# Experts chosen and scattered earlier, and the last batch's expert work placed between its sorted tiles

### Which function is being tuned?

```python
def _L0_ffn_ref(x, Wsh_up, Wsh_down, Wrt_up, Wrt_down, W_router):
    xt = x.reshape(B * S, H)                       # 2048 tokens x 256
    sh_mid = gelu(einsum('th,ehd->ted', xt, Wsh_up))         # 2 shared experts, D = 128
    shared_out = einsum('ted,edh->th', sh_mid, Wsh_down)
    probs = softmax(xt @ W_router)                            # 16 routed experts
    top_v, top_i = top_k(probs, 2)
    gate = sum(one_hot(top_i, 16) * top_v[..., None], axis=1)
    rt_mid = gelu(einsum('th,ehd->ted', xt, Wrt_up))
    routed_out = einsum('ted,edh->th', rt_mid * gate[:, :, None], Wrt_down)
    return shared_out + routed_out
x = x + latent_attention(layernorm(x))
x = x + _L0_ffn_ref(layernorm(x))
x = x + block_attention(layernorm(x))
x = x + _L0_ffn_ref(layernorm(x))
```

### What was edited?

In the latent attention the first half's choice and rank come one step earlier and its sort two steps earlier, and its first 4 of 16 puts are placed ahead of attention's last scale on GpSimd, 6 more ahead of batch 3's reciprocal root and 6 behind it. The last batch's turn, route, shared experts, and the second half's choice, rank and sort are placed between the first layer's sorted tiles; they use the PSUM pair pQ there. In the second expert layer the same work is put in another order, all of it still ahead of the tiles. In this cut, lines left out are banks passed by batch, and the same `between` hook in the other two engines' tile loops.

```diff
-            def tensor_tiles(self, pe):
+            def tensor_tiles(self, pe, between={}):
...
                     down(t)
+                    if t in between:
+                        between[t]()
...
+            def vector_mark(self, dve, link, u):
+                pr, mk, top8, find = self.pr, self.mk, self.top8, self.find
                 for i in range(self.HALF):
...
-            def gpsimd_put(self, pool, u):
+            def gpsimd_put(self, pool, u, tiles=None):
                 pool.wait_ge(self.s_index, u + 1)
-                for i in range(self.HALF):
+                for i in range(self.HALF) if tiles is None else tiles:
                     for s in range(2):
...
-            f.banks(pT=pT, pU=pL, pD=pP, pSU=pT, pSD=pT, pR=(bk[0], bk[0], bk[0], bk[2]), pS=(bk[0], bk[3]))
+            late = (pT, pT, pT, pQ)
+            f.banks(pT=pT, pU=pL, pD=pP, pH=late, pSU=late, pSD=late, pR=(bk[0], bk[0], bk[0], bk[2]), pS=(bk[0], bk[3]))
...
+                        if s == 14:
+                            pe.wait_ge(f.s_sadd, NT)
+                            f.tensor_rank(pe, 0)
                         if 2 <= s < NTILE + 2:
                             turn(s - 2)
                             value(s - 2)
...
                                 pe.wait_ge(f.s_raw, 1)
                             open_turn(s // NT + 1)
                             open_query(s // NT + 1)
-                        if s in (8, 12):
-                            pe.wait_ge(s_qs, 3 * DC)
-                            if s == 12:
-                                pe.wait_ge(f.s_sadd, NT)
-                            f.tensor_turn(pe, s // 4 - 2)
-                            f.tensor_route(pe, s // 4 - 2)
-                        if s == 11:
-                            pe.wait_ge(s_qs, 4 * DC)
+                        if s in (8, 11):
+                            pe.wait_ge(s_qs, (3 if s == 8 else B) * DC)
+                            f.tensor_turn(pe, 0 if s == 8 else 1)
+                            f.tensor_route(pe, 0 if s == 8 else 1)
+                        if s == 12:
+                            pe.wait_ge(f.s_raw, 2)
                             f.tensor_shared_up(pe, 0)
                             f.tensor_shared_down(pe, 0)
-                        if s == 13:
-                            pe.wait_ge(f.s_raw, 2)
+                        if s == 15:
+                            pe.wait_ge(f.s_index, 1)
                             f.tensor_shared_up(pe, 1)
                             f.tensor_shared_down(pe, 1)
-                        if s == 15:
+                        if s == 17:
                             pe.wait_ge(f.s_sadd, 2 * NT)
-                            f.tensor_rank(pe, 0)
-                    pe.wait_ge(f.s_index, 1)
-                    f.tensor_turn(pe, 2)
-                    f.tensor_route(pe, 2)
+                            f.tensor_turn(pe, 2)
+                            f.tensor_route(pe, 2)
                     pe.wait_ge(f.s_raw, 3)
                     f.tensor_shared_up(pe, 2)
                     f.tensor_shared_down(pe, 2)
                     pe.wait_ge(f.s_sadd, 3 * NT)
-                    f.tensor_turn(pe, 3)
                     pe.wait_ge(s_xo, NTILE)
-                    f.tensor_route(pe, 3)
-                    f.tensor_shared_up(pe, 3)
-                    f.tensor_rank(pe, 1)
-                    f.tensor_shared_down(pe, 3)
-                    pe.wait_ge(f.s_sadd, 4 * NT)
-                    f.tensor_tiles(pe)
+
+                    def last_shared_up():
+                        pe.wait_ge(f.s_raw, 4)
+                        f.tensor_shared_up(pe, 3)
+
+                    def last_rank():
+                        pe.wait_ge(f.s_smid, B * E_SH)
+                        f.tensor_rank(pe, 1)
+
+                    def last_shared_down():
+                        pe.wait_ge(f.s_index, 2)
+                        f.tensor_shared_down(pe, 3)
+
+                    f.tensor_tiles(pe, {2: lambda: f.tensor_turn(pe, 3), 5: lambda: f.tensor_route(pe, 3),
+                                        10: last_shared_up, 16: last_rank, 21: last_shared_down})
...
+                        if s == 13:
+                            f.scalar_exp(act, 0)
...
-                        if s in (8, 12):
-                            f.scalar_keep(act, s // 4 - 2)
-                        if s in (11, 13):
-                            f.scalar_shared(act, s // 2 - 5)
-                        if s == 14:
-                            f.scalar_exp(act, 0)
-                    f.scalar_keep(act, 2)
+                        if s in (8, 11):
+                            f.scalar_keep(act, 0 if s == 8 else 1)
+                        if s in (12, 15):
+                            f.scalar_shared(act, s // 3 - 4)
+                        if s == 17:
+                            f.scalar_keep(act, 2)
                     f.scalar_shared(act, 2)
-                    f.scalar_keep(act, 3)
-                    f.scalar_exp(act, 1)
-                    f.scalar_shared(act, 3)
-                    f.scalar_tiles(act)
+                    f.scalar_tiles(act, {4: lambda: f.scalar_keep(act, 3), 9: lambda: f.scalar_exp(act, 1),
+                                         13: lambda: f.scalar_shared(act, 3)})
...
-                        if s in (12, 14):
-                            f.vector_shared(dve, s // 2 - 6)
+                        if s in (13, 16):
+                            f.vector_shared(dve, s // 3 - 4)
...
-                        if s in (9, 13):
-                            f.vector_raw(dve, s // 4 - 2)
+                        if s in (9, 12):
+                            f.vector_raw(dve, s // 3 - 3)
+                        if s == 12:
+                            f.vector_spread_logits(dve, link, 0)
                         if s == 13:
-                            f.vector_spread_logits(dve, link, 0)
+                            f.vector_choose(dve, link, 0)
+                            f.vector_mark(dve, link, 0)
                         if s == 14:
-                            f.vector_choose(dve, link, 0)
-                        if s == 16:
                             f.vector_sort(dve, link, 0)
                     dve.wait_ge(s_xo, NTILE)
                     f.vector_spread(dve, link, 3)
                     f.vector_raw(dve, 2)
-                    f.vector_normal(dve, 3)
                     f.vector_shared(dve, 2)
-                    f.vector_raw(dve, 3)
-                    f.vector_spread_logits(dve, link, 1)
-                    f.vector_choose(dve, link, 1)
-                    f.vector_sort(dve, link, 1)
-                    f.vector_shared(dve, 3)
-                    f.vector_tiles(dve)
+
+                    def last_logits():
+                        f.vector_raw(dve, 3)
+                        f.vector_spread_logits(dve, link, 1)
+
+                    f.vector_tiles(dve, {2: lambda: f.vector_normal(dve, 3), 8: last_logits,
+                                         11: lambda: f.vector_choose(dve, link, 1), 13: lambda: f.vector_mark(dve, link, 1),
+                                         18: lambda: f.vector_sort(dve, link, 1), 23: lambda: f.vector_shared(dve, 3)})
                     f.vector_weigh(dve)
...
+                        if s == 15:
+                            pool.wait_ge(d_fill, 16 * 16)
+                            f.gpsimd_put(pool, 0, range(0, 2))
                         if s:
                             scale(s - 1)
-                    pool.wait_ge(d_fill, 16 * 16)
-                    f.gpsimd_put(pool, 0)
+                    f.gpsimd_put(pool, 0, range(2, 5))
                     f.gpsimd_root(pool, 3)
+                    f.gpsimd_put(pool, 0, range(5, f.HALF))
                     f.gpsimd_put(pool, 1)
...
-                    for b in range(B):
+                    def enter(b):
                         if b:
                             pe.wait_ge(f.s_hTs, b * DC)
                         f.tensor_turn(pe, b)
-                        if b >= 2:
-                            pe.wait_ge(f.s_raw, b - 1)
+                        if b == 2:
+                            pe.wait_ge(f.s_index, 1)
+                        if b == 3:
+                            pe.wait_ge(f.s_raw, 2)
                         f.tensor_route(pe, b)
-                    f.tensor_shared_up(pe, 0)
-                    pe.wait_ge(f.s_raw, 3)
+
+                    def shared_up(b):
+                        if b:
+                            pe.wait_ge(f.s_smid, b * E_SH)
+                        f.tensor_shared_up(pe, b)
+
+                    def shared_down(b):
+                        if b:
+                            pe.wait_ge(f.s_sadd, b * NT)
+                        f.tensor_shared_down(pe, b)
+
+                    enter(0)
+                    enter(1)
+                    shared_up(0)
+                    pe.wait_ge(f.s_raw, 1)
                     f.tensor_rank(pe, 0)
```

(77 more changed lines are left out.)

### What did one profiled run look like?

One profiled execution on the slowest core, in us unless ns is written; L12 is line 12 of the kernel. 1 busy time (PEld: TensorE's weight loads), 2 busy tenths in 40 slices (PEclk: granted clock), 3 DMA queues, 4 the chain that ended last, 5 costly groups with the idle time before them and its releaser, 6 DMA issues. The chain is left out here.

```text
span 1264.7 us, 21454 instructions
## 1 busy us (share of the span) xinstructions
PE 972.2 (77%) x6296; PEld 698.1 (55%) x6296; DVE 807.7 (64%) x3760; ACT 634.2 (50%) x1331; POOL 404.8 (32%) x512
## 2 busy tenths in 40 slices
PE   3578867799047789888889888898898885598980
PEld 2356655688025465565556555665566653467870
DVE  2899973534365586677786877868768663553342
ACT  2445442387014365664666656757557563123860
POOL 1444326324632110241411412414115032227044
PEclk9788988799566698998989989989899898578995
DMA  8800001577300000000000000000000000416854
GB/s 261 242 1 2 1 2 62 167 249 231 100 11 0 1 1 1 2 1 2 1 2 1 2 3 2 2 1 1 1 1 2 1 1 1 144 36 229 284 175 133
DMA packets 70650, 74.55 MB, mean 59 GB/s; under 512 B 6905, under 2 KB 66434, under 8 KB 70530
## 3 DMA queue, kind: packets, MB, share of 16 engines
q1 hardware_dynamic: 64386, 56.33, 13.8%
q0 software_dynamic: 6144, 16.79, 4.2%
HBM read 38.23 MB, written 34.87 MB: 58 GB/s over the span
## 5 line engine op out<-in xcount | busy, mean ns | idle before, releaser
L1797 DVE TENSOR_REDUCE b_negmax<-b_bank 128x1 f32<-128x384 f32 (+3 forms) x384 | 227.7, 598 | 157.5 <-PE b_bank L1462 152.0
L1669 ACT ACTIVATE b_PT<-b_bank 128x512 f32<-128x512 f32 x320 | 189.0, 599 | 145.4 <-PE b_bank L1493 140.2
L1460 PE MATMUL b_bank<-b_KT,b_QT 128*128 128x128 f32 (+3 forms) x512 | 192.2, 417 | 35.7 <-ACT b_QT L1653 16.7
L1489 PE MATMUL b_bank<-b_QT,b_KT 128*128 128x512 f32 (+3 forms) x512 | 160.1, 375 | 0.4 <-ACT b_PT L1669 0.4
L1907 POOL TENSOR_TENSOR b_rot<-b_rotA,b_rotB 128x256 f32<-128x256 f32 x32 | 23.3, 729 | 351.3 <-DVE b_rotB L1734 345.2
L1460 PEld LDWEIGHTS b_bank<-b_KT,b_QT 128*128 128x128 f32 x512 | 94.8, 206 | 55.6 <-DVE b_negmax L1797 22.5
L1437 PE MATMUL b_bank<-b_identr,b_rows 128*128 128x128 f32 x512 | 93.4, 313 | 35.9 <-DVE b_rows L1785 34.1
L507 DVE COPY f_w_now<-f_w 128x512 f32 x124 | 54.5, 440 | 87.5 <-PE f_bank L355 41.8
L1437 PEld LDWEIGHTS b_bank<-b_identr,b_rows 128*128 128x128 f32 x512 | 78.5, 221 | 44.3 <-DVE b_rows L1785 21.7
L1927 POOL TENSOR_TENSOR b_rms<-b_ms,minus_half 128x16 f32<-128x16 f32 x32 | 92.4, 2901 | 27.7 <-DVE b_ms L1850 27.7
L1489 PEld LDWEIGHTS b_bank<-b_QT,b_KT 128*128 128x128 f32 x512 | 89.3, 204 | 21.6 <-issue 16.2
(11 more groups left out here) (272 smaller groups left out, 2116.5 us busy)
## 6 DMA issues: line engine op xcount, KB each, us to landing
f_xs<-sorted_x SPq DMA_DIRECT2D x28, 512.0 KB, 7.8
sorted_y<-f_xs SPq DMA_DIRECT2D x28, 512.0 KB, 7.4
sorted_x<-zeros SPq DMA_DIRECT2D x14, 512.0 KB, 6.1
f_w<-in_L_ffn_Wrt_up_dram SPq DMA_DIRECT2D x32, 128.0 KB, 2.8
f_w<-in_L_ffn_Wrt_down_dram SPq DMA_DIRECT2D x32, 128.0 KB, 2.9
x<-ttn_a_hidden_states_dram SPq DMA_DIRECT2D x4, 512.0 KB, 5.4
out_dram<-x SPq DMA_DIRECT2D x4, 512.0 KB, 4.6
f_xs<-sorted_x SPq DMA_DIRECT2D x4, 384.0 KB, 9.5
```

The lines of the kernel that those rows point to most:

```text
L1460: pe.matmul(o[:, k, :], QT[:, p, i * P:wd], KT[:, 2 * p + a, 0:wd], start=(k == 0), stop=True, skip_group_check=True)
L1489: pe.matmul(o, K[:, 2 * q + a, j * P:(j + 1) * P], Q[:, q, j * P:T], start=(len(at) == 1), stop=True, skip_group_check=True)
L1669: act.activation(PT[:, r0:r0 + len(heads), c0:c0 + wd], bank[:, sbank[(N2 * p + n) % 2], 0:wd * len(heads)].rearrange("p (h w) -> p h w", ...
L1797: dve.tensor_reduce(negmax[:, p % 2, i, heads[0]:heads[0] + len(heads)], bank[:, rbank[use % 2], 0:wd * len(heads)].rearrange("p (h w) -> ...
```

### What were the times without the change?

| | |
|---|---|
| time, median of 3 runs (lowest to highest) | 1270.98 us (1264.89 to 1271.35) |
| the profiled execution: time, span | 1266.43 us, 1264.7 us |
| PE (TensorE matmul) busy | 972.2 us, 77% |
| DVE (VectorE) busy | 807.7 us, 64% |
| ACT (ScalarE) busy | 634.2 us, 50% |
| POOL (GpSimd) busy | 404.8 us, 32% |
| put, L547, 64 transfers | 64.3 us busy, 1004 ns each |
| get of the first halves, L558, 32 transfers | 31.5 us busy, 985 ns each |
| mean granted TensorE clock | 0.87 |

### Faster or slower?

The edit cost 0.99% of the run time.

The changed kernel takes 1280.76 us (median of 4 runs, 1280.04 to 1281.66); the kernel before, run beside it, 1268.28 us (median of 4). The ratio is 1.0099, 95% interval 1.0065 to 1.0134: slower.

What follows compares the result with a forecast made beforehand. Both expert stages were taken to end in 62 sorted TensorE tiles, bounded by when these start and what delays them. The sum, -6 +4 and a microsecond or two either way in attention, gave about 1268 us, 8 in 10 between 1256 and 1278.

Steps and rivals of the forecast that it cites:

- Tile 0 some 21 us earlier, at about 222 us, because the last six puts wait for the root of batch 3: First expert stage: tile 0 starts at about 222 us instead of 243.5, some 21 us earlier, after six late puts.
- The second half's index hangs on the tiles; TensorE waits at tile 31: First stage: second half's index at about 256 us instead of 240.5, tile 31 at 283; first half's tiles out near 270.
- The tiles end at 318 to 320, perhaps 4 us lost: First expert stage: 31 more tiles end at 318 to 320 us, against 314.5 before; nothing gained, perhaps 4 us lost.
- 6 us gained in the second stage, since TensorE's own work becomes the limit and two batches' turns and routes run at the higher clock: Second expert stage: index about 12 us earlier, TensorE's reordered work limits, tiles start at about 1148 us, 6 us gained.
- The strongest way to slower, 1278 us: hand-overs that stall the tiles, and later puts: First expert stage: inserted pieces stall the tiles at each hand-over, second half's puts come later still: 1278 us; slower 0.24.

### Why was the prediction wrong?

I expected 1268 us (1256 to 1278): nothing gained, perhaps 4 us lost, in the first expert stage, and 6 us gained in the second. It took 1280.76 us, ratio 1.0099.

**The main cause** is the placing of the last batch's work and of the second half's choice, rank and sort between the first stage's sorted tiles. With that work put back ahead of the tiles and the rest of the change kept, the kernel took 1265.36 us, 0.9953 of the kernel before, and the first stage ended at 342.2 us instead of 360.5. With attention's last steps as before, the same placing moved that end from 342.7 to 359.1. Busy time of the changed kernel's tiles, first the whole stretch, then piece by piece (PE, PEld, DVE, ACT, POOL, granted clock, DMA share, GB/s):

```profile
228.00:330.50 102.50, 89.61 (x553) 76.33 (x553) 37.75 (x117) 63.35 (x192) 29.84 (x30) 0.90 0.55 182
...
228.00:234.50 6.50, 6.44 (x25) 5.48 (x26) 0.58 (x2) 2.75 (x8) 0.00 (x0) 0.50 1.09 349
234.50:247.00 12.50, 12.00 (x91) 10.77 (x89) 4.22 (x11) 8.89 (x25) 0.00 (x0) 1.00 0.24 77
267.35:272.00 4.65, 4.65 (x18) 4.08 (x19) 1.17 (x3) 1.72 (x6) 3.74 (x4) 0.50 0.32 113
272.00:285.60 13.60, 13.34 (x86) 11.58 (x85) 5.46 (x13) 8.25 (x26) 10.00 (x11) 1.00 0.28 98
290.40:296.40 6.00, 6.00 (x25) 5.33 (x26) 0.85 (x2) 2.72 (x8) 0.00 (x0) 0.54 1.04 340
296.40:308.00 11.60, 11.60 (x87) 10.60 (x86) 4.27 (x10) 9.81 (x33) 0.00 (x0) 1.00 1.09 371
```

The tiles take 102.5 us where they took 70.7 with the work ahead of them. TensorE is busy for 89.61 us instead of 70.06 and idle for 12.9 instead of 0.6. The inserted matmuls are 10.6 us of the busy time (1.04 turn, 1.85 route, 3.60 up, 0.5 rank, 3.62 down). The 12.3 us more of idle time are 4.7 behind the sort, 4.7 for the second half's fetch at tile 31, 1.9 behind the choice's exponential, and small waits. The other 8.9 us of busy time go with the clock: behind the three standstills (4.2 us for the fetch ahead of tile 0, 4.7 behind the sort, 4.7 at tile 31) it was granted 0.50, 0.50 and 0.54, the lower of its two levels, 1.2 of 2.4 GHz, for stretches of 6.5, 4.7 and 6.0 us (17.2 us in all, about half of it lost), and then 1.00 again. The Trainium skill, "TensorE: Matmul & The Clock Gate", section "HAM oscillation — how this bites in real kernels", says that waits for DMA between groups of matmuls throttle the clock and the next group then starts at half rate; the trace agrees, with 0.50 to 0.54 behind each of the three, of which one was a wait for VectorE and not for a transfer. Ahead of the tiles the same work delayed them by 14.0 us (228.0 to 242.0). So 14 us were saved at the start and 31.8 paid inside: 17.8 us, close to the 18.3 by which the end moved. This split is read from the trace. One part of it a run took away: with the sort in six pieces (and the index's pieces moved to the front) the low clock behind the sort was gone, and the last tile ended 2.0 us earlier than with the sort in one.

Step by step:

- *Tile 0 some 21 us earlier, at about 222 us, because the last six puts wait for the root of batch 3.* The mechanism was right, the time off by 6 us: 228.0. I allowed attention's last steps a microsecond or two; they ended 8 us later (211.3 instead of 203.4 us), and the last six puts went on at 215.1 where I had about 206: the shared experts of batch 1, now in a later step, kept TensorE waiting 5.6 us for ScalarE, and batch 2's turn and route went ahead of the last projection. Putting those steps back did not bring the 6 us: with them alone as before, all 16 puts stood behind one another again, tile 0 came at 226.9 and the kernel took 1282.89 us. A kernel with the split puts and an attention that ends on time was not run.
- *The second half's index hangs on the tiles; TensorE waits at tile 31.* Right in kind: the index came at 264.3 us, 36.3 us after tile 0 (forecast 34), but TensorE waited there 4.7 us and not 13, since the first half's tiles ran out at 285.7 and not near 270. With the index's pieces moved to the front that wait was gone, and the first stage ended at 355.7, 4.8 us earlier; the same order made the wait behind the choice longer, so what the index alone cost stays open.
- *The tiles end at 318 to 320, perhaps 4 us lost.* This is the term that failed: they ended at 330.5, and the stage lost 16.7. About 6 us of that miss are tile 0's later start, from the step above. The rest is the tiles' own stretch, 102.5 us where I had 96 to 98. Its idle time is in sum what I forecast (12.9 us; 13 at tile 31 alone), so the excess is in the busy time: I priced the inserted TensorE work, but put the low clock behind each standstill at nothing, and it was 8.9 us. I also charged TensorE nothing for VectorE's sort, which stopped it for 4.7 us because tile 19's weights are copied behind it. With the sort cut into six pieces between six weight copies it still cost 4.9 us, without the low clock behind it.
- *6 us gained in the second stage, since TensorE's own work becomes the limit and two batches' turns and routes run at the higher clock.* Right in kind, and somewhat more: 8.9 us in the trace, and with the new order of this stage alone the kernel took 1265.42 us, 0.9943 of before. 5.6 us are tile 0's earlier start, which is the 6 that I forecast; the other 3.3, which I had not, are the tiles: 69.8 us at a granted clock of 1.00 instead of 73.2 at 0.96 behind the old wait for the fetch.
- *The strongest way to slower, 1278 us: hand-overs that stall the tiles, and later puts.* That is what happened (the second half's first put at 264.6 us instead of 240.8), by more than I had allowed; I gave slower a chance of 0.24.

### What carries over to other kernels?

Before placing work into a loop, look at what idles in that loop: between these tiles TensorE was busy for 70.06 of 70.7 us and VectorE had 0.67 us between two weight copies, in a tile of 1.1, so inserted work was paid in full, with a low clock after each standstill, while ahead of the loop it stood in time that was partly idle anyway. A chain that a later part of the same loop needs (index, scatter, fetch: 26 us from 264.3 to 290.4) should start ahead of that loop. An earlier start of half a chain brings little where its last link still waits for the old event: here six puts behind one root, and tile 0 at 228.0 us with the early puts, 226.9 without.

### What did the hardware show that I had not expected?

A standstill of TensorE cost much of its length again behind it: after 4.2, 4.7 and 4.7 us of waiting it ran 6.5, 4.7 and 6.0 us at half the clock, with tiles of 2.1 us instead of 1.1. In the kernel with the sort cut into six pieces, tiles with a wait of 0.5 to 0.9 us in most of them were granted 1.00 (256 to 262 us). In the same kernel waits of 3.09 and 1.28 us in two neighbouring tiles were followed by 0.50 (247.8 to 252.4 us).

ScalarE changed its tables twice for one exponential between the tiles of the changed kernel:

```profile
246.03 1.28 ACT L379 ACT_TABLE_LOAD   x1
...
247.32 0.31 ACT L379 ACTIVATE f_pr<-f_lg 128x128 f32<-128x128 f32 x1
...
247.92 1.28 ACT L410 ACT_TABLE_LOAD   x1
```

Each load took 1.28 us, and the activation followed it within 0.02 us. The Trainium skill, "ScalarE: Activation LUTs", section "What ACT_TABLE_LOAD costs", gives 1283 ns for the load, which agrees, and 1380 ns of draining beside it, which these rows do not show.
